# Moving the ELU's place, its use and the output store in a two-layer graph attention kernel

## The chip, the cores and the metric

The kernel runs on one core of a Trainium2 chip. The metric is the device time of one execution in microseconds; the kernel before takes 2168.01 us, the median of three runs (2161.31 to 2169.75). The engines named below are TensorE (PE), VectorE (DVE), ScalarE (ACT), GpSimd (POOL) and SyncE (SP), each with its own queue of instructions that run in order.

## The reference, cut to what matters

Two graph attention layers over 8192 nodes with 128 features; `adj` is an 8192 x 8192 matrix of int32 zeros and ones.

```python
h = jnp.maximum(_layernorm(x), 0.0)
x = x + _L0_gnn_ref(h, L0_gnn_W, L0_gnn_a, adj, 8192)
h = jnp.maximum(_layernorm(x), 0.0)
x = x + _L1_gnn_ref(h, adj, L1_gnn_W, L1_gnn_a)

def _L0_gnn_ref(input, W, a, adj, M):
    h = input @ W
    e = leaky_relu((h @ a_src)[:, None] + (h @ a_dst)[None, :], 0.2)
    valid = (adj > 0) & (h.sum(axis=1) != 0)[None, :]
    att = where(valid, softmax(where(valid, e, -1e9), axis=1), 0.0)
    L = valid.sum(axis=1)
    attention = where(att >= 1e-4, att, 0.0) * L[:, None]
    attention = where((att.max(axis=1) > 1e-4)[:, None], attention, 0.0)
    return elu(h + attention @ h)
```

The second layer is the same without the threshold, the count `L` and the ELU.

## The kernel before, in words

Each layer has a preparation (`prepare`: layer norm, h = input W, the exponentials of the scores) and then a fast path over all pairs of nodes. The change is in the first layer's fast path, `fast_path_0`.

Rows of the output are done in eight groups of 1024 (g = 0 to 7). For each group TensorE sums over 64 tiles of 128 source nodes (j = 0 to 63). VectorE forms a tile of weights, 128 x 1024, from the scores and the edges (`form_tile`, L903) into a ring of four buffers (`RING`), and TensorE multiplies it in eight matmuls into four PSUM banks (`sum_tile`, L910). VectorE waits for `summed` before it writes a buffer of the ring again; TensorE waits for `formed`.

The edges come from `adj`. A group has two chunks of 32 pieces, a piece being 128 x 1024 int32, half a megabyte. POOL loads the pieces with indirect DMAs into six buffers (`load_piece`, L197, `NA` = 6); it waits for `masked` before a buffer is loaded again. ScalarE turns each piece into bytes with a steep sigmoid (`mask_piece`, L206). A chunk has two halves of 16 pieces, each with its own pack buffer. VectorE transposes a half in four instructions (`turn_edges`, L219) into a ring of five edge blocks; SP also stores each block to DRAM for the second layer (`store_block`, L948). The transposes of a half wait until its 16 pieces are masked, and the first piece of a half waits until the fourth transpose of that half of the chunk before is done. Chunk c is masked and transposed while the tiles of chunk c - 1 are formed: chunk 2g + 1 during tiles 0 to 31 of group g, called the odd half here, chunk 2g + 2 during tiles 32 to 63, the even half. The places of the eight transposes among the 32 tiles of a half group are the keys of `turn_at` (15, 17, 19, 24, then 25, 27, 29, 31).

A group's result is finished while the next group is formed, in five steps of VectorE whose places are the keys of `finish_at`: the scales behind tile 5, two times four products of sums and scales plus h behind tiles 7 and 9 (these release `acc_read`), then the ELU's combination (step 3, L1059, which waits for `y_exp_ready`) and the addition of the residual (step 4, L1062, which releases `out_ready`). Between steps 2 and 3 ScalarE has to do the ELU's exponential: `elu(g)` waits for `acc_read`, does a Relu with the sign turned (L986) and an Exp (L988). Sigmoid and Exp need different tables, so a table load stands ahead of the Exp and another ahead of the next mask. `elu` stands in ScalarE's list of pieces behind a piece with a fixed number.

SP's list has, for each chunk, four block stores, and in each second chunk the store of the finished group (`store_out`, L952, which waits for `out_ready`) and the loads of the next residuals (`load_residuals`, L957 and L961). The number of edges in a row is summed once per group by a reduction on VectorE (L1091) and joined by TensorE behind tile 44.

Of the kernel before, what the change touches and what calls it, by code (L numbers as in the profile page):

```python
# [52 lines left out]
BK = 4  # L53
HALVES = 2
COLS = 2
# [20 lines left out]
def kernel_program(nc, x, adj, W0, a0, W1, a1, out):  # L76
# [15 lines left out]
    with ctx:  # L92
# [90 lines left out]
        def each_quarter():  # L183
            return [(b, slice(b * BP, (b + 1) * BP)) for b in range(BK)]
# [25 lines left out]
        def turn_number(chunk, h, s):  # L210
            return chunk * HALVES * SUBS + h * SUBS + s + 1
# [665 lines left out]
        def sums_of(g):  # L877

            four = bank(g % 2 * (G // 2), G // 2).rearrange("p (k c) -> p k c", c=256)
            return four[:, :, F]  # L880
# [33 lines left out]
        def tiles(ap):  # L914
            return ap.rearrange("p (t f) -> p t f", t=G)

        def fast_path_0(x_in, x_to):
# [27 lines left out]
            def sync_rows(sp):  # L945
                def store_block(block):
                    sp.wait_ge(turned, turn_number(block // SUBS, HALVES - 1, block % SUBS))
                    sp.dma_start(edgesT[block], edge_blocks[:, block % ER]).then_inc(edges_stored[block % ER], 16)  # L948

                def store_out(g):  # L950
                    sp.wait_ge(out_ready, g + 1)
                    sp.dma_start(out_view[g], tiles(ye)).then_inc(stored, 16)  # L952

                def load_residuals(g):
                    if g >= 1:
                        sp.wait_ge(acc_read, g)
                    sp.dma_start(tiles(hr), h_view[g]).then_inc(hr_loaded, 16)  # L957
                    if g >= 1:
                        sp.wait_ge(out_ready, g)
                    for b, rows in each_quarter():  # L960
                        sp.dma_start(tiles(xr)[rows], x_view[b, :, g * G:(g + 1) * G, :]).then_inc(xr_loaded, 16)  # L961

                load_r(sp, r_loaded, 0)
                for chunk in range(1, NG * COLS + 1):
                    for i in range(PIECES):
                        if i in (4, 7, 10, 13):
                            store_block((chunk - 1) * SUBS + (i - 4) // 3)
                        if chunk == 1 and i == 14:
                            load_r(sp, r_loaded, 1)
                            load_r(sp, r_loaded, 2)  # L970
                        if chunk % COLS == 0:
                            g = chunk // COLS - 1
                            if i == 15 and g >= 1:
                                store_out(g - 1)
                            if i == 16:
                                load_residuals(g)
                store_out(NG - 1)
                sp.wait_ge(stored, 16 * NG)
                for i in range(ER):
                    sp.wait_ge(edges_stored[i], 16 * len(range(i, NG * NSUB, ER)))  # L980

            def scalar_rows(act):
                def elu(g):

                    act.wait_ge(acc_read, g + 1)
                    nc.scalar.activation(ye, yy, ACT.Relu, scale=-1.0).then_inc(y_neg_ready, 1)  # L986
                    act.wait_ge(y_neg_ready, g + 1)
                    nc.scalar.activation(ye, ye, ACT.Exp, scale=-1.0).then_inc(y_exp_ready, 1)  # L988

                for chunk in range(1, NG * COLS):  # L990
                    for i in range(PIECES):
                        mask_piece(act, chunk * PIECES + i)
                        if chunk % COLS == 1 and chunk > 1 and i == BK * BK:
                            elu(chunk // COLS - 1)
                elu(NG - 1)

# [21 lines left out]
            def vector_rows(dve):  # L1018
                links = [0]

                def link(ins):

                    links[0] += 1
                    ins.then_inc(chain, 1)
                    dve.wait_ge(chain, links[0])

                def scales(g):
                    eight = slice(g * G, (g + 1) * G)
                    nc.vector.tensor_scalar(fl[:], r_col[:, eight], low_exp[:, 1:2], low_exp[:, 0:1],
                                            ALU.max, ALU.mult)  # L1030
                    dve.wait_ge(summed, (g + 1) * T)
                    link(nc.vector.tensor_scalar(inv[:], sums_of(g), SMALL, None, ALU.max))
                    nc.vector.scalar_tensor_tensor(at_risk[:, eight], sums_of(g), THR * 1.001, fl[:],
                                                   ALU.mult, ALU.is_gt)
                    link(nc.vector.reciprocal(inv[:], inv[:]))
                    dve.wait_ge(counted, g + 1)
                    link(nc.vector.tensor_tensor(inv[:], inv[:], counts_at(g), ALU.mult))
                    dve.wait_ge(hr_loaded, 16 * (g + 1))

                def scaled(g, k):  # L1040
                    cols = slice(k * F, (k + 1) * F)
                    return nc.vector.scalar_tensor_tensor(yy[:, cols], acc_tile(g, k)[:, 0:F], inv[:, k:k + 1],  # L1042
                                                          hr[:, cols], ALU.mult, ALU.add)

                def finish(g, step):
                    if step == 0:
                        scales(g)
                        if g >= 1:
                            dve.wait_ge(stored, 16 * g)
                    elif step == 1:  # L1050
                        for k in range(G // 2):
                            scaled(g, k)
                    elif step == 2:
                        for k in range(G // 2, G):
                            last = scaled(g, k)
                        last.then_inc(acc_read, 1)
                    elif step == 3:
                        dve.wait_ge(y_exp_ready, g + 1)
                        link(nc.vector.scalar_tensor_tensor(ye, ye, -1.0, yy, ALU.add, ALU.max))  # L1059
                    else:  # L1060
                        dve.wait_ge(xr_loaded, 16 * BK * (g + 1))
                        nc.vector.tensor_tensor(ye, ye, xr, ALU.add).then_inc(out_ready, 1)  # L1062

                finish_at = {5: 0, 7: 1, 9: 2, 34: 3, 36: 4}
                turn_at = {15: (0, 0), 17: (0, 1), 19: (0, 2), 24: (0, 3), 25: (1, 0), 27: (1, 1), 29: (1, 2), 31: (1, 3)}

                fold(h_folded, 0)
                dve.wait_ge(r_loaded[0], 16)
                for g in range(NG):
                    if g == 1:  # L1070
                        dve.wait_ge(r_loaded[1], 16)
                        dve.wait_ge(r_loaded[2], 16)
                    for j in range(T):
                        m = g * T + j
                        if j % SBT == 0:
                            dve.wait_ge(turned, turn_number(m // CT, HALVES - 1, j // SBT % SUBS))
                        if m >= RING:
                            dve.wait_ge(summed, m - RING + 1)
                        form_tile(g, j, wTs[m % RING]).then_inc(formed, 1)
                        if g == 0 and j % (T // FOLDS) == 0 and j < T - T // FOLDS:  # L1080
                            fold(h_folded, j // (T // FOLDS) + 1)
                        if g >= 1 and j in finish_at:
                            finish(g - 1, finish_at[j])
                        if m // CT + 1 < NG * COLS and j % CT in turn_at:
                            h, s = turn_at[j % CT]
                            block = (m // CT + 1) * SUBS + s
                            if block >= ER:
                                dve.wait_ge(formed, (block - ER + 1) * SBT)
                            turn_edges(dve, m // CT + 1, h, s)
                        if j == 38:  # L1090
                            nc.vector.tensor_reduce(quarter_counts[:], cnt[g % 2][:], AX.X, ALU.add)\  # L1091
                                .then_inc(quartered, 1)
                for step in range(5):
                    finish(NG - 1, step)

                dve.wait_ge(out_ready, NG)
                nc.vector.tensor_reduce(flag[:, 0:1], at_risk[:], AX.X, ALU.max)
# [212 lines left out]
```

## Time and profile before

| | us |
|---|---|
| median of three runs | 2168.01 |
| profiled execution | 2169.75 |
| its span | 2167.9 |
| PE busy (matmuls) | 1944.8 |
| VectorE busy | 1622.1 |
| ScalarE busy | 830.0 |
| POOL busy | 630.1 |

The page divides the span into 40 slices of some 54 us. In the first 22 the fast path of layer 0 and its preparation run, with all 16 DMA engines busy for nine tenths and ScalarE at seven to eight tenths; from slice 24 on the second layer runs, with TensorE at nine tenths, no ScalarE and little DMA. A busy TensorE is not TensorE at its peak, since the ends of matmuls are modelled; whether it waits is read from the list of waits.

### The profile page before, as it was taken

The numbers are of one execution on the slowest core, as the hardware profiler recorded it, in microseconds if no ns is written. First come the engines' busy times: TensorE is split into PE (matmuls) and PEld (weight loads), VectorE is DVE, ScalarE is ACT, GpSimd is POOL, SyncE is SP. The second block draws the span as 40 slices with busy tenths as digits, with TensorE's granted clock in tenths as the row PEclk, the third lists the DMA queues.
The fourth block names the chain that finished last, engine by engine and source line by source line (L and its number), as shares of the span: only waits on it lengthen the run. The fifth ranks groups of instructions, "written<-read, shape, count | busy, mean of one in ns | idle before, by whom it ended". The sixth has DMA issues, their size and how long they took to land. (4 is left out here: it accounts for less than half of the span.)

```text
span 2167.9 us, 38155 instructions
## 1 busy us (share of the span) xinstructions
PE 1944.8 (90%) x16852; PEld 1931.1 (89%) x16852; DVE 1622.1 (75%) x1877; ACT 830.0 (38%) x1212; POOL 630.1 (29%) x523
## 2 busy tenths in 40 slices
PE   0569999999898999999892699999999999999997
PEld 0468989999898999999892699999999999999997
DVE  4558877888787788878774677777777777777775
ACT  2957787877778777777601300000000000000000
POOL 3436566666666656665400000000000000000000
PEclk9789999999999999999996799999999999999998
DMA  7889999999999999999713422222232122222210
GB/s 195 272 338 362 357 317 346 344 372 352 338 353 322 340 340 365 342 356 357 271 35 90 159 106 79 98 78 79 78 98 78 65 92 79 98 77 80 79 59 12
DMA packets 156146, 447.47 MB, mean 206 GB/s; under 512 B 13504, under 2 KB 71232, under 8 KB 139328
## 3 DMA queue, kind: packets, MB, share of 16 engines
q0 software_dynamic: 73728, 268.47, 35.5%
q1 hardware_dynamic: 82240, 176.44, 23.0%
q8 instruction: 134, 2.20, 0.4%
q14 instruction: 44, 0.36, 0.0%
HBM read 365.04 MB, written 79.82 MB: 205 GB/s over the span
## 5 line engine op out<-in xcount | busy, mean ns | idle before, releaser
L910 PE MATMUL psum<-h_all,arena 128*128 128x129 f32 x16384 | 1867.9, 278 | 84.2 <-DVE arena L903 84.1
L910 PEld LDWEIGHTS psum<-h_all,arena 128*128 128x128 f32 x16384 | 1861.7, 194 | 89.2 <-DVE arena L903 62.9
L903 DVE SCALAR_TENSOR_TENSOR arena<-arena,rho_col 128x1024 f32<-128x1024 f32 x1024 | 1294.6, 1280 | 323.4 <-PE psum L910 313.1
L206 ACT ACTIVATE arena<-arena,half_step 128x1024 uint8<-128x1024 int32 x512 | 727.0, 1442 | 231.1 <-DMA arena<-in_adj_dram,piece_rows 227.5
L197 POOL DMA_INDIRECT arena<-in_adj_dram,piece_rows x512 | 621.0, 1213 | 430.6 <-ACT arena L206 362.0
L219 DVE STREAM_TRANSPOSE arena<-arena 128x1024 f32<-128x1024 f32 x128 | 157.8, 1236 | 115.8 <-ACT arena L206 115.8
L206 ACT ACTIVATION_READ_ACCUMULATOR arena<-arena,half_step 128x1 f32 x512 | 90.8, 177 | 0.0
L517 PE MATMUL psum<-ident,arena 128*128 128x128 f32 x128 | 27.1, 351 | 54.2 <-DVE arena L399 54.2
L517 PEld LDWEIGHTS psum<-ident,arena 128*128 128x128 f32 x128 | 21.1, 186 | 55.5 <-DVE arena L399 54.8
L525 PE MATMUL psum<-arena 128*128 128x131 f32 x256 | 46.5, 339 | 24.2 <-ACT arena L494 24.2
L525 PEld LDWEIGHTS psum<-arena 128*128 128x128 f32 x256 | 41.2, 242 | 29.4 <-ACT arena L494 29.2
L375 DVE BATCH_NORM_STATS2 arena<-arena 128x6 f32<-128x128 f32 x128 | 25.5, 276 | 25.9 <-DMA arena<-in_x_dram 22.4
L986 ACT ACTIVATE arena<-arena 128x1024 f32<-128x1024 f32 x8 | 8.4, 1046 | 77.3 <-DVE arena L1042 77.3
L399 DVE TENSOR_SCALAR arena<-arena 128x128 f32<-128x128 f32 x128 | 33.5, 342 | 0.3
L494 ACT ACTIVATE arena<-psum 128x512 f32<-128x512 f32 x32 | 19.5, 608 | 12.4 <-PE psum L517 12.2
L530 PE MATMUL psum<-ident,arena 128*128 128x128 f32 x2 | 0.9, 474 | 25.5 <-DMA a_three<-in_L_gnn_a_dram 25.5
L530 PEld LDWEIGHTS psum<-ident,arena 128*128 128x128 f32 x2 | 0.4, 183 | 25.5 <-DMA a_three<-in_L_gnn_a_dram 25.5
L206 ACT ACT_TABLE_LOAD x12 | 15.4, 1283 | 16.1 <-PEq L225 12.8
L480 ACT ACTIVATE h_all<-psum 128x512 f32<-128x512 f32 x32 | 19.3, 604 | 5.8 <-PE psum L525 4.8
L899 DVE TENSOR_TENSOR h_all<-h_all,D_col 128x1024 f32<-128x1024 f32 x16 | 19.5, 1218 | 0.0
L1042 DVE SCALAR_TENSOR_TENSOR arena<-psum,inv,arena 128x128 f32<-128x128 f32 x64 | 17.8, 342 | 0.0
L1207 DVE SCALAR_TENSOR_TENSOR arena<-mean_row,fl,arena 128x128 f32<-128x128 f32 x64 | 17.5, 347 | 0.3
(99 smaller groups left out, 166.7 us busy)
## 6 DMA issues: line engine op xcount, KB each, us to landing
edgesT<-arena SPq DMA_DIRECT2D x64, 1024.0 KB, 9.8
arena<-edgesT SPq DMA_DIRECT2D x64, 1024.0 KB, 4.8
arena<-in_adj_dram,piece_rows POOLq DMA_INDIRECT x512, 7.8
arena<-r_mid SPq DMA_DIRECT2D x2, 3072.0 KB, 22.5
arena<-in_x_dram SPq DMA_DIRECT2D x16, 256.0 KB, 9.1
h_mid<-h_all SPq DMA_DIRECT2D x16, 256.0 KB, 5.8
arena<-h_mid SPq DMA_DIRECT2D x8, 512.0 KB, 25.2
arena<-in_x_dram SPq DMA_DIRECT2D x32, 128.0 KB, 15.7
```

The costliest lines, as they stand in the source:

```text
L197: pool.indirect_dma_start(adj_in[n % NA], None, adj_pieces, bass.IndirectOffsetOnAxis(ap=piece_rows[:, column:column + 1], axis=0))\
L206: nc.scalar.activation(pack_bytes[h][:, k, a], adj_in[n % NA], ACT.Sigmoid, bias=half_step[:, 0:1], scale=STEEP, accum_out=cnt[g % 2][:, a ...
L219: nc.vector.transpose(edge_words[:, block % ER, h], pack_words[h][:, s * SBT:(s + 1) * SBT])\
L375: last = nc.vector.bn_stats(st[:, t, :], x_all[:, t, :])
L399: last = nc.vector.tensor_scalar(hn[:, t, :], x_all[:, t, :], mean[:, t:t + 1], rstd[:, t:t + 1], ALU.subtract, ALU.mult)
L480: nc.scalar.activation(h_all[:, tiles, 0:F], h_ps[q % 2][:, :, 0:F], ACT.Identity)\
L494: nc.scalar.activation(hnT[q % 2], hn_ps[q % 2], ACT.Relu, accum_out=hn_sums[:, q:q + 1])\
L517: last = nc.tensor.transpose(hn_ps[q % 2][:, i * P:(i + 1) * P], hn[:, q * QT + i, :], ident[:])
L525: last = nc.tensor.matmul(h_ps[q % 2][:, i, :], hnT[q % 2][:, i * P:(i + 1) * P], W_ext, start=True, stop=True)
L899: nc.vector.tensor_tensor(h_all[:, c, 0:F], h_all[:, c, 0:F], D[:, c].to_broadcast([P, T // FOLDS, F]), ALU.mult).then_inc(h_folded, 1)
L903: return nc.vector.scalar_tensor_tensor(wT.rearrange("p (k n) -> p k n", k=BK), r_of(g), rho_col[:, j:j + 1], edge_bytes[:, (g * NSUB + j ...
L910: last = nc.tensor.matmul(acc_tile(g, k), wT[:, k * P:(k + 1) * P], h_all[:, j, :], start=(j == 0 and k % 2 == 0), stop=(j == T - 1), skip ...
```

## The change

Four numbers change. In the ELU's list on ScalarE `elu` moves from behind piece 16 to behind piece 26 of the odd chunk. On VectorE finishing steps 3 and 4 move from behind tiles 34 and 36 to behind tiles 14 and 16, and the reduction of the counts from behind tile 38 to behind tile 36. On SP the output store moves ahead of the four block stores of its chunk. All waits on semaphores stay what they were.

```diff
--- before.py
+++ after.py
@@ -970,7 +970,7 @@
                             load_r(sp, r_loaded, 2)
                         if chunk % COLS == 0:
                             g = chunk // COLS - 1
-                            if i == 15 and g >= 1:
+                            if i == 2 and g >= 1:
                                 store_out(g - 1)
                             if i == 16:
                                 load_residuals(g)
@@ -990,7 +990,7 @@
                 for chunk in range(1, NG * COLS):
                     for i in range(PIECES):
                         mask_piece(act, chunk * PIECES + i)
-                        if chunk % COLS == 1 and chunk > 1 and i == BK * BK:
+                        if chunk % COLS == 1 and chunk > 1 and i == 26:
                             elu(chunk // COLS - 1)
                 elu(NG - 1)
 
@@ -1061,7 +1061,7 @@
                         dve.wait_ge(xr_loaded, 16 * BK * (g + 1))
                         nc.vector.tensor_tensor(ye, ye, xr, ALU.add).then_inc(out_ready, 1)
 
-                finish_at = {5: 0, 7: 1, 9: 2, 34: 3, 36: 4}
+                finish_at = {5: 0, 7: 1, 9: 2, 14: 3, 16: 4}
                 turn_at = {15: (0, 0), 17: (0, 1), 19: (0, 2), 24: (0, 3), 25: (1, 0), 27: (1, 1), 29: (1, 2), 31: (1, 3)}
 
                 fold(h_folded, 0)
@@ -1087,7 +1087,7 @@
                             if block >= ER:
                                 dve.wait_ge(formed, (block - ER + 1) * SBT)
                             turn_edges(dve, m // CT + 1, h, s)
-                        if j == 38:
+                        if j == 36:
                             nc.vector.tensor_reduce(quarter_counts[:], cnt[g % 2][:], AX.X, ALU.add)\
                                 .then_inc(quartered, 1)
                 for step in range(5):
```

On ScalarE, in the first layer's fast path, the rows from its start to the first ELU (L206 are masks, L986 Relu, L988 the table load for Exp):

```order
 L1247 COMPARE_AND_BRANCH
 L206 ACT_TABLE_LOAD
-L206 ACTIVATE arena,cnt<-arena,half_step 128x1024 x81
+L206 ACTIVATE arena,cnt<-arena,half_step 128x1024 x91
 L986 ACTIVATE arena<-arena 128x1024
 L988 ACT_TABLE_LOAD
```

The ELU comes ten masks later; the 64 masks between two ELUs stay 64.

On VectorE before, from the second four products of a group's finish (L1042, behind tile 9) on, L903 being tiles, L219 transposes, L1059 and L1062 finishing steps 3 and 4:

```order
L1042 SCALAR_TENSOR_TENSOR arena<-psum,inv,arena 128x128 x4
L903 SCALAR_TENSOR_TENSOR arena<-arena,rho_col 128x1024 x6
L219 STREAM_TRANSPOSE arena<-arena 128x8x128
L903 SCALAR_TENSOR_TENSOR arena<-arena,rho_col 128x1024 x2
L219 STREAM_TRANSPOSE arena<-arena 128x8x128
```

And the same place with the change:

```order
L1042 SCALAR_TENSOR_TENSOR arena<-psum,inv,arena 128x128 x4
L903 SCALAR_TENSOR_TENSOR arena<-arena,rho_col 128x1024 x5
L1059 SCALAR_TENSOR_TENSOR arena<-arena 128x1024
L903 SCALAR_TENSOR_TENSOR arena<-arena,rho_col 128x1024
L219 STREAM_TRANSPOSE arena<-arena 128x8x128
L903 SCALAR_TENSOR_TENSOR arena<-arena,rho_col 128x1024
L1062 TENSOR_TENSOR arena<-arena 128x1024
L903 SCALAR_TENSOR_TENSOR arena<-arena,rho_col 128x1024
L219 STREAM_TRANSPOSE arena<-arena 128x8x128
```

Steps 3 and 4 stand ahead of the first and the second transpose; the eight transposes behind them keep their tiles.

On SP with the change, one group of the first layer (L948 block stores, L952 output store, L957 and L961 residual loads); before, the eight block stores stood together and L952 behind them:

```order
L948 DMA edgesT<-arena 128x8192 x4
L952 DMA x_mid<-arena 128x8x128
L948 DMA edgesT<-arena 128x8192 x4
L957 DMA arena<-h_mid 128x8x128
L961 DMA arena<-in_x_dram 32x8x128 x4
```

The output store stands between the two times four block stores, and the residual loads follow the second four at once.

## Rows read from the trace of the kernel before

**Rows 1.** The page: its span, and the chain that ended last, by line

```profile
span 2167.9 us, 38155 instructions
...
PE psum L910 40%; DVE arena L903 1%; DVE arena L1214 1%; DVE arena L1207 1%; DMA arena<-r_mid 0%; DVE inv L1202 0%; DVE fl L1200 0%; DVE inv L1201 0%; SPq L1246 0%; SPq L1148 0%; DVEq L1258 0%; SPq L1247 0%
```

**Rows 2.** The list of waits: us in total, times, longest

```profile
POOL arena L197 <- ACT arena L206: 362.0, 302, 22.3
...
ACT arena L206 <- DMA arena<-in_adj_dram,piece_rows: 227.5, 198, 6.7
DVE arena L219 <- ACT arena L206: 115.8, 19, 10.4
PE psum L910 <- DVE arena L903: 84.1, 25, 10.1
ACT arena L986 <- DVE arena L1042: 77.3, 1, 77.3
...
DVE arena L1059 <- ACT arena L988: 3.5, 1, 3.5
```

**Rows 3.** Timeline of ScalarE, group 3, first half: start us, length us, engine, line

```profile
498.93 1.41 ACT L206 ACTIVATE arena<-arena,half_step 128x1024 uint8<-128x1024 int32 x1
...
534.39 1.04 ACT L986 ACTIVATE arena<-arena 128x1024 f32<-128x1024 f32 x1
535.45 1.28 ACT L988 ACT_TABLE_LOAD   x1
536.75 1.06 ACT L988 ACTIVATE arena<-arena 128x1024 f32<-128x1024 f32 x1
537.82 1.28 ACT L206 ACT_TABLE_LOAD   x1
...
551.62 1.45 ACT L206 ACTIVATE arena<-arena,half_step 128x1024 uint8<-128x1024 int32 x1
...
562.35 1.42 ACT L206 ACTIVATE arena<-arena,half_step 128x1024 uint8<-128x1024 int32 x1
```

**Rows 4.** Timeline of VectorE, the same half group and one transpose of the next

```profile
532.27 1.28 DVE L903 SCALAR_TENSOR_TENSOR arena<-arena,rho_col 128x1024 f32<-128x1024 f32 x1 [0.50 <-PE psum L910]
...
551.41 1.24 DVE L219 STREAM_TRANSPOSE arena<-arena 128x1024 f32<-128x1024 f32 x1
...
562.55 1.25 DVE L219 STREAM_TRANSPOSE arena<-arena 128x1024 f32<-128x1024 f32 x1 [8.68 <-ACT arena L206]
...
574.27 3.63 DVE L903 SCALAR_TENSOR_TENSOR arena<-arena,rho_col 128x1024 f32<-128x1024 f32 x3
577.82 1.22 DVE L1059 SCALAR_TENSOR_TENSOR arena<-arena 128x1024 f32<-128x1024 f32 x1
...
617.66 1.24 DVE L219 STREAM_TRANSPOSE arena<-arena 128x1024 f32<-128x1024 f32 x1
```

**Rows 5.** Timeline of ScalarE: shortest and longest odd chunk, piece 0 to ELU

```profile
376.18 1.42 ACT L206 ACTIVATE arena<-arena,half_step 128x1024 uint8<-128x1024 int32 x1
...
410.74 1.05 ACT L986 ACTIVATE arena<-arena 128x1024 f32<-128x1024 f32 x1
...
626.29 1.43 ACT L206 ACTIVATE arena<-arena,half_step 128x1024 uint8<-128x1024 int32 x1
...
663.93 1.04 ACT L986 ACTIVATE arena<-arena 128x1024 f32<-128x1024 f32 x1
```

**Rows 6.** Windows: length, busy PE, PEld, DVE, ACT, POOL, clock, DMA share, GB/s

```profile
533.90:553.10 19.20, 19.20 (x175) 19.20 (x174) 17.46 (x15) 19.14 (x26) 12.93 (x11) 1.00 0.81 265
598.70:619.30 20.60, 20.60 (x187) 20.60 (x186) 17.71 (x16) 16.25 (x25) 14.05 (x12) 1.00 1.03 325
1072.00:1077.70 5.70, 5.70 (x26) 5.70 (x27) 5.70 (x5) 0.00 (x0) 0.00 (x0) 0.50 0.80 329
```

**Rows 7.** Timeline of ScalarE: first and last of the seven ELUs, six groups apart

```profile
284.84 1.04 ACT L986 ACTIVATE arena<-arena 128x1024 f32<-128x1024 f32 x1
...
1041.77 1.04 ACT L986 ACTIVATE arena<-arena 128x1024 f32<-128x1024 f32 x1
```

## The prediction

> **What bounds the kernel now.** I read first the page's chain of the work that ended last: TensorE's L910 with VectorE's L1214 and L1207 [rows 1], which are the second layer's finishing lines. No line of that layer is touched, so the question is what sets the pace of the first layer's eight groups. The list of waits answers it [rows 2]. ScalarE's mask activations (L206) wait for nothing but adjacency pieces from DMA (227.5 us in all, no row with VectorE as releaser); VectorE's transposes (L219) wait for those masks (115.8 us in 19 waits); TensorE's matmuls wait for VectorE's formed tiles (84.1 us in 25 waits). So the order is DMA, ScalarE, VectorE, TensorE, and POOL, which issues the pieces, is held by ScalarE's six buffers (362.0 us). Two more rows of that list matter: ScalarE waited at an ELU once only (77.3 us) and VectorE waited for an ELU once only (3.5 us). Both are the ELU of the last group, which is outside the loops and stays. The seven ELUs inside cost no wait at all today.
>
> Then one group closely, the fourth (g = 3). In the ACT row of the timeline [rows 3] piece 0 of chunk 7 starts at 498.93, the ELU sits behind piece 16 from 534.39 to 537.81 (Relu 1.04, table load 1.28, Exp 1.06), a second table load ends at 539.10, piece 26 is masked at 553.07, and chunk 8 begins at 562.35. In the DVE row [rows 4] tile j = 14 is formed by 533.55, the fourth transpose of the first half starts at 551.41, the fifth waits 8.68 us for ScalarE and starts at 562.55, the half group ends at 574.27, and only at 577.82 is the ELU's result used, 40 us after it was there. That slack is what the change spends.
>
> **The change part by part.** *ELU behind piece 26, its use behind tile 14.* Nothing is added or removed. POOL's queue holds only the pieces and is held by ScalarE as before. Without the ELU between, ten more pieces are masked after 534.39. Their pace has two bounds: 1.39 us (ten pieces that follow the pause, 539.1 to 553.07, when the ring had filled during the pause) [rows 3], and DMA at the throughput of rows 6, 325 GB/s in a stretch where it is fully busy, 1.6 us for a piece of 0.52 MB. I take 1.5, 15.0 us, and add the ELU's 3.42: its Exp now ends at 534.39 + 18.4 = 552.8. VectorE comes to its use at 533.55. **The wait is 19 us, in a place where there was none.** Behind it on VectorE's queue stand tile 15, all eight transposes of the half group and every later tile; TensorE has at most four formed tiles left, at 1.78 us each (a tile of 1.28 us and the 0.50 us that VectorE waits for TensorE ahead of it) [rows 4], so it runs dry some 6 us into the wait.
>
> *What VectorE does after the wait.* Without waits four transposes and six tiles take 11.7 us (562.55 to 574.27) and a tile alone 1.21 (three in 3.63) [rows 4], so a transpose is 1.12. Up to the end of the fourth transpose VectorE has ten tiles, four transposes and two finishing steps of 1.22 us: 12.1 + 4.5 + 2.4 = 19.0 us. Then tile 25 and the 11.7 us: 12.9. From the end of Exp to the end of the half group that is 31.9 us for 17 tiles, which TensorE would do in 30.3, so it regains nothing there.
>
> *The wait that goes.* The 8.68 us at the fifth transpose [rows 4] disappears, since ScalarE's last piece is then masked at about 552.8 + 1.3 + 5 x 1.4 = 561, before VectorE arrives at 573. In its place ScalarE is now the one to wait: piece 0 of the next chunk overwrites what the fourth transpose reads, so it starts at 552.8 + 19.0 = 571.8 instead of 562.35. One group: the half ends 18.4 + 31.9 = 50.3 us behind piece 16 instead of 574.27 - 534.39 = 39.9, **10.4 us late**.
>
> *The next half.* From 574.27 the fourth transpose of the even half ends 44.6 us later (617.66 + 1.2) [rows 4], paced by TensorE. ScalarE's even chunk took 63.9 us (562.35 to 626.29) [rows 3, 5] and limited that half; now it starts with all six buffers landed, because DMA goes on while ScalarE waits about 10 us. I take it that four of the six pieces were still to land, 6 us of DMA at 1.5 each (bounds: none and six, 0 and 9): 57.9 us. Measured from the end of Exp, ScalarE is through at 19.0 + 57.9 = 76.9 and VectorE's transpose at 31.9 + 44.6 = 76.5: a tie, so the even half's wait for ScalarE goes as well and part of the loss is won back.
>
> *The odd chunk.* From piece 0 to the end of piece 16: 34.6 us at the shortest, 37.6 at the longest of the six chunks between the first and the last ELU [rows 5], 35.5 in group 3. I take 36, less 1 for pieces landed ahead: 35.
>
> *The sum.* One cycle from piece 16 to piece 16: 18.4 + 31.9 + 44.6 + 35 = 129.9 us. Before it was (1041.77 - 284.84) / 6 = 126.2 [rows 7]. Six cycles: 6 x 3.7 = 22.2 us. The last of the seven ELUs adds its 10.4 us once, with no even chunk behind it; TensorE paces the rest of the layer. Together **+32.6 us**. The profiled execution took 2169.75 us (span 2167.9 [rows 1]), 1.7 above the median of the three runs; 2168.0 + 32.6 = 2200.6, forecast 2200.
>
> *The output store and residual loads on SP.* The store waits for the same finishing step, now at tile 16, and is ahead of the four edge stores, which wait for transposes at tiles 25 to 31; so SP is held by nothing that it was not held by, and the residual loads move from behind tile 36 to behind tile 31, five tiles earlier. The bytes are the same. Bounds: nothing, if they fall into ScalarE's wait, or 7 x 1.5 us = 10 us either way, if a store as long as a piece now meets a stretch in which DMA is full, or leaves one. I take nothing.
>
> *The count reduction, tile 38 to 36.* One short reduction, two tiles earlier, read by TensorE at tile 44: nothing, hidden by the ring of tiles.
>
> *TensorE's clock.* After a wait TensorE comes back at half clock: in the stretch from 1072.0 to 1077.7, behind a gap of 7 us, the granted clock was 0.50 [rows 6], the 1.2 GHz level. That took half of 5.7 us, 2.9. With seven gaps of some 13 us, bounds are 0 and 7 x 2.9 = 20 us. I take 0: VectorE's 17 tiles after the wait leave TensorE 31.9 - 30.3 = 1.6 us, its ring of four holds the rest, and the even half begins with the ring as it does today behind its own gaps. The same clock loss is already in the before. The Trainium skill ("TensorE: Matmul & The Clock Gate", section on HAM oscillation) holds that a wait in the loop that lets the array idle makes each following burst start cold, paid once per wait; the trace agrees on the gap before 1072.0. By that rule alone the time would be 2200.6 + 20, about 2221 us.
>
> *The table load.* The two loads around the ELU take 1.28 us each and Exp starts 0.02 us behind the first [rows 3]. The Trainium skill ("ScalarE: Activation LUTs", section on what a table load costs) puts a drain of 1.38 us beside every load; here the rows show none between load and Exp, and the measurement decides. With it each cycle would be 1.4 us longer, about 2210 us.
>
> **The rivals.** *No catching up (2245 us).* If the pieces landed during ScalarE's wait save nothing, because DMA was going to be full anyway, the even chunk keeps its 63.9 us, ScalarE is 6.4 us behind VectorE in every cycle, and piece 16 comes 36 behind piece 0 instead of 35: 32.6 + 6 x 7.4 = 77. For it: DMA is busy with a share of 1.03 in the even half [rows 6]. Against: in the odd half the share is 0.81, so a pause of ScalarE does empty the queue; the six buffers exist for that.
>
> *ScalarE gets ahead (2163 us, no change).* If VectorE becomes the slower chain, ScalarE is held at both halves and starts each odd chunk with six landed pieces: 30 us instead of 35, and pieces at 1.39: cycle 17.3 + 31.9 + 44.6 + 30 = 123.8, which makes 6 x -2.4 + 9.3 = -5. For it: the tie above. Against: an even half in which ScalarE would have to be over 6 us ahead, where rows give it none.
>
> *Faster (2143 us).* DMA is what the layer waits for, and today it loses (1 - 0.81) x 19.2 = 3.6 us per group to the ELU's pause [rows 6]. If the pause at piece 26 falls where the queue is full anyway, and VectorE's 19 us are covered by TensorE's tiles, 7 x 3.6 = 25 us come back. It decides from the point at which Exp ends less than 6 us behind tile 14; the rows put it 19 behind, so this needs pieces at 0.2 us each and is very unlikely.
>
> **How the numbers follow.** My forecast, with its clock and pace variants, has 0.80; no catching up 0.10; ScalarE ahead 0.07; faster 0.03. The forecast's own ends: 1.39 us for a piece and 34.6 - 1 for the odd chunk give 6 x 1.2 + 9.3 = 16.5, so 2184; 37.6, a pace of 1.6 and 20 us of clock give 6 x 7.3 + 11.4 + 20 = 75, so 2243, which meets the rival. Both ends together are unlikely; 2182 to 2238 holds 8 in 10. Half a percent is 10.8 us, about what a measurement of this kernel tells from none (three runs lie 8.4 us apart): slower by more than that 0.90, within it 0.07, faster 0.03.
>
> **What would show it.** Right, if the waits list L1059 behind L988 some eight times with 100 to 125 us in all (19 in the first such group, some 16 later); if the transposes' wait for L206 falls to under a third of 115.8 us; if L206 waits for transposes some six times 8 to 12 us; if TensorE has seven gaps of 9 to 16 us in the odd halves and none above 2 us in the even ones; and if the spacing of the Relus is 128 to 132 us. Wrong, if Exp ends before tile 14, if the even halves keep their wait for L206, or if the second layer's tiles change.

## The result and the profile after

The changed kernel takes 2233.7 us, the median of four runs (2227.14 to 2237.49); the kernel before, 2168.88. The ratio is 1.0303, with a 95% interval from 1.0266 to 1.034: slower by 3.0%, some 65 us. The forecast was slower by 32.6 us. The direction and the place are those of the forecast, the size is twice as large and lies nearer to the rival "no catching up" (+77) than to the forecast itself.

The page of the changed kernel, its span, busy times and the page's rows of 40 slices for TensorE, TensorE's clock and DMA:

```profile
span 2238.8 us, 38155 instructions
PE 1939.0 (87%) x16852; PEld 1925.8 (86%) x16852; DVE 1620.5 (72%) x1877; ACT 827.4 (37%) x1212; POOL 613.6 (27%) x523
PE   0569969799696997969797579999999999999997
PEclk9789989899898998989899789999999999999998
DMA  7899979989799898979930252222222122222210
```

All busy times are within 1% of those before (POOL's within 3%); only waiting was added. In the first layer's slices DMA now falls to 7 and 8 once per group, and TensorE to 6 and 7.

The list of waits of the changed kernel, over the whole span (us in total, times, longest), which answers to [rows 2]:

```profile
POOL arena L197 <- ACT arena L206: 440.5, 324, 22.5
...
ACT arena L206 <- DMA arena<-in_adj_dram,piece_rows: 226.2, 191, 6.1
PE psum L910 <- DVE arena L903: 157.1, 20, 19.4
DVE arena L1059 <- ACT arena L988: 149.6, 8, 22.6
...
ACT arena L206 <- DVE arena L219: 65.0, 6, 10.8
...
DVE arena L219 <- ACT arena L206: 42.5, 10, 10.4
```

The wait for Exp is there: 149.6 us in eight waits, where there were 3.5 in one. The wait of ScalarE for a transpose is there too, 65.0 us in six, which the list before does not have at all. The transposes' wait for ScalarE fell from 115.8 to 42.5. ScalarE's wait for DMA is what it was (227.5 before).

One odd half of the changed kernel, group 3, in ScalarE's timeline (start, length, engine, line), which answers to [rows 3]:

```profile
557.44 1.43 ACT L206 ACTIVATE arena<-arena,half_step 128x1024 uint8<-128x1024 int32 x1
...
574.56 1.04 ACT L986 ACTIVATE arena<-arena 128x1024 f32<-128x1024 f32 x1
575.62 1.28 ACT L988 ACT_TABLE_LOAD   x1
576.91 1.06 ACT L988 ACTIVATE arena<-arena 128x1024 f32<-128x1024 f32 x1
...
584.80 1.43 ACT L206 ACTIVATE arena<-arena,half_step 128x1024 uint8<-128x1024 int32 x1
...
597.07 1.45 ACT L206 ACTIVATE arena<-arena,half_step 128x1024 uint8<-128x1024 int32 x1 [10.79 <-DVE arena L219]
...
657.02 1.45 ACT L206 ACTIVATE arena<-arena,half_step 128x1024 uint8<-128x1024 int32 x1 [0.17 <-DMA arena<-in_adj_dram,piece_rows]
```

And VectorE's timeline of the same stretch, which answers to [rows 4]:

```profile
554.09 1.28 DVE L903 SCALAR_TENSOR_TENSOR arena<-arena,rho_col 128x1024 f32<-128x1024 f32 x1 [0.50 <-PE psum L910]
578.00 1.23 DVE L1059 SCALAR_TENSOR_TENSOR arena<-arena 128x1024 f32<-128x1024 f32 x1 [22.62 <-ACT arena L988]
...
595.74 1.24 DVE L219 STREAM_TRANSPOSE arena<-arena 128x1024 f32<-128x1024 f32 x1
...
609.77 2.44 DVE L903 SCALAR_TENSOR_TENSOR arena<-arena,rho_col 128x1024 f32<-128x1024 f32 x2
...
653.20 1.24 DVE L219 STREAM_TRANSPOSE arena<-arena 128x1024 f32<-128x1024 f32 x1
...
656.96 1.25 DVE L219 STREAM_TRANSPOSE arena<-arena 128x1024 f32<-128x1024 f32 x1 [1.30 <-ACT arena L206]
```

Read them in turn. Piece 16 ends when piece 17 starts, at 557.44. The ten pieces take 17.1 us and the ELU 3.4, so Exp ends at 577.97. VectorE has stood 22.62 us behind tile 14. From there it works without a gap: the fourth transpose ends some 19.0 us later and the half group 31.8 us later, at 609.77. ScalarE had masked its last piece at 586.23 and waits 10.79 us for that fourth transpose. From 597.07 its even chunk takes 59.95 us, to 657.02 (63.9 before), and the even half's fifth transpose still waits 1.30 us for it.

TensorE in the same stretch, with the rows that show its gap:

```profile
554.78 6.42 PE L910 MATMUL psum<-h_all,arena 128*128 128x129 f32 x56
580.60 11.66 PE L910 MATMUL psum<-h_all,arena 128*128 128x129 f32 x82 [19.40 <-DVE arena L903]
```

Its four formed tiles carry it to 561.2, and then it idles 19.4 us.

### The profile page after: what moved, and what is told of

It is laid out like the page before. It is cut to its first block and busy times, and to the rows that moved or that the text cites. A ratio compares the mean times of both kernels' runs of the same rounds, so it can differ in the third digit from the quotient of the medians.

```text
span 2238.8 us, 38155 instructions
## 1 busy us (share of the span) xinstructions
PE 1939.0 (87%) x16852; PEld 1925.8 (86%) x16852; DVE 1620.5 (72%) x1877; ACT 827.4 (37%) x1212; POOL 613.6 (27%) x523
## 5 line engine op out<-in xcount | busy, mean ns | idle before, releaser
L910 PEld LDWEIGHTS psum<-h_all,arena 128*128 128x128 f32 x16384 | 1858.8, 194 | 161.9 <-DVE arena L903 136.3
L903 DVE SCALAR_TENSOR_TENSOR arena<-arena,rho_col 128x1024 f32<-128x1024 f32 x1024 | 1292.4, 1279 | 322.1 <-PE psum L910 311.7
L206 ACT ACTIVATE arena<-arena,half_step 128x1024 uint8<-128x1024 int32 x512 | 724.7, 1440 | 294.4 <-DMA arena<-in_adj_dram,piece_rows 226.2
L197 POOL DMA_INDIRECT arena<-in_adj_dram,piece_rows x512 | 604.5, 1181 | 503.8 <-ACT arena L206 440.5
L219 DVE STREAM_TRANSPOSE arena<-arena 128x1024 f32<-128x1024 f32 x128 | 157.4, 1233 | 42.5 <-ACT arena L206 42.5
L1059 DVE SCALAR_TENSOR_TENSOR arena<-arena 128x1024 f32<-128x1024 f32 x8 | 9.8, 1225 | 149.6 <-ACT arena L988 149.6
L206 ACT ACTIVATION_READ_ACCUMULATOR arena<-arena,half_step 128x1 f32 x512 | 90.8, 177 | 0.0
L986 ACT ACTIVATE arena<-arena 128x1024 f32<-128x1024 f32 x8 | 8.3, 1041 | 87.6 <-DVE arena L1042 87.6
L206 ACT ACT_TABLE_LOAD x12 | 15.4, 1283 | 16.1 <-PEq L225 12.8
L1042 DVE SCALAR_TENSOR_TENSOR arena<-psum,inv,arena 128x128 f32<-128x128 f32 x64 | 17.8, 342 | 0.0
## 6 DMA issues: line engine op xcount, KB each, us to landing
arena<-in_x_dram SPq DMA_DIRECT2D x32, 128.0 KB, 17.1
```

Of the source, the lines that this page charges most:

```text
L197: pool.indirect_dma_start(adj_in[n % NA], None, adj_pieces, bass.IndirectOffsetOnAxis(ap=piece_rows[:, column:column + 1], axis=0))\
L206: nc.scalar.activation(pack_bytes[h][:, k, a], adj_in[n % NA], ACT.Sigmoid, bias=half_step[:, 0:1], scale=STEEP, accum_out=cnt[g % 2][:, a ...
L219: nc.vector.transpose(edge_words[:, block % ER, h], pack_words[h][:, s * SBT:(s + 1) * SBT])\
L903: return nc.vector.scalar_tensor_tensor(wT.rearrange("p (k n) -> p k n", k=BK), r_of(g), rho_col[:, j:j + 1], edge_bytes[:, (g * NSUB + j ...
L910: last = nc.tensor.matmul(acc_tile(g, k), wT[:, k * P:(k + 1) * P], h_all[:, j, :], start=(j == 0 and k % 2 == 0), stop=(j == T - 1), skip ...
```

## The experiments

Each kernel ran beside the kernel before on the same chip; the first four share one set of its runs (2163.96 us), the second four another (2165.02).

**Theory.** The loss is VectorE's wait for Exp, handed on: the fourth transpose comes late, ScalarE cannot start the next chunk, and DMA, which can load only six pieces ahead, stands still. **Rivals.** The early store and residual loads collide with the pieces; or the loss is TensorE's idle time; or ScalarE's pause behind piece 26 costs DMA time by itself.

### The ELU moved alone

```diff
-                        if chunk % COLS == 1 and chunk > 1 and i == BK * BK:
+                        if chunk % COLS == 1 and chunk > 1 and i == 26:
```

against the kernel before.

> The kernel before with one edit: the ELU behind piece 26; its use stays behind tiles 34 and 36, the output store and the reduction where they were. Theory (the loss is VectorE's wait for Exp behind tile 14, handed on to ScalarE and DMA): Exp ends some 19 us behind piece 16, VectorE comes to its use over 40 us behind it, so no wait, and 2160 to 2175 us. Rival (ScalarE's pause at piece 26 itself costs DMA time, as it empties the queue at a worse moment): 10 us or more above before, 2180 to 2200.

Measured: 2170.87 us, ratio 1.0039 (1.0027 to 1.0052). The wait for Exp is back to 3.5 us in one. So the pause at its new place costs some 7 us of the 65 (6 to 11 by the interval), inside what was expected and below the rival's 2180 us. The cycle, from the end of one odd chunk's piece 16 to the next one's, is that of before in the trace (126.2 us). But the profiled execution was the fastest of the six, 2164.19 us, so where the 7 us of the others lie was not found.

### The ELU put back, the rest of the change left

```diff
-                        if chunk % COLS == 1 and chunk > 1 and i == 26:
+                        if chunk % COLS == 1 and chunk > 1 and i == BK * BK:
```

against the changed kernel.

> The changed kernel with the ELU put back behind piece 16; early use (tiles 14 and 16), early store and early residual loads stay. Theory of the wait: VectorE waits some 4 us per group for Exp, less than the 6 us that TensorE has in its ring, and the half group still ends with ScalarE's last piece, so 2163 to 2178 us. Rival (the early store and residual loads collide with the pieces, and that is what kept the even half from winning back time): most of the loss stays, above 2190.

Measured: 2175.48 us, ratio 1.0047 (1.0032 to 1.0062). The list of waits of this kernel:

```profile
DVE arena L1059 <- ACT arena L988: 36.7, 8, 5.9
DVE arena L219 <- ACT arena L206: 87.6, 18, 10.4
```

The early use alone makes VectorE wait some 5 us per group, and most of that only takes the place of the wait at the transposes (115.8 before). The early store and residual loads, all of them present here, leave over 50 of the 65 us unexplained: the first rival fell. The late ELU costs 7 us alone, the early use with the early store and loads 12, and all together 65.

### The output store put back

```diff
-                            if i == 2 and g >= 1:
+                            if i == 15 and g >= 1:
```

against the changed kernel.

> The changed kernel with the output store put back behind the block stores of its chunk; ELU and use stay late and early. Theory of the wait: no difference from the changed kernel within 6 us, 2228 to 2240. Rival (the store ahead of the block stores collides): at least 20 us are won back, below 2214.

Measured: 2231.75 us, ratio 1.0309 (1.0271 to 1.0348). The interval is nearly that of the changed kernel (1.0266 to 1.034): no difference of the store's place is clear of the noise.

### The use behind tiles 20 and 22

```diff
-                finish_at = {5: 0, 7: 1, 9: 2, 14: 3, 16: 4}
+                finish_at = {5: 0, 7: 1, 9: 2, 20: 3, 22: 4}
```

against the changed kernel.

> The changed kernel with the ELU's use behind tiles 20 and 22 instead of 14 and 16, that is behind the third transpose and not ahead of the first. VectorE still waits for Exp, some 8 to 10 us per group. Theory (the loss runs through ScalarE, which cannot start the next chunk before the fourth transpose, and through DMA, which stands still meanwhile): the fourth transpose now ends some 9 us behind Exp, just as ScalarE is through with its chunk, so ScalarE's waits for transposes all but vanish and the time is 2165 to 2185. Rival (the loss is TensorE's time without tiles, whoever waits): about half of the waiting stays and so half of the loss, 2195 to 2215.

Measured: 2177.6 us, ratio 1.0065 (1.0042 to 1.0089). The list of waits of this kernel:

```profile
PE psum L910 <- DVE arena L903: 87.6, 25, 10.0
DVE arena L1059 <- ACT arena L988: 62.8, 8, 10.9
ACT arena L206 <- DVE arena L219: 1.9, 6, 0.3
```

VectorE still waits 62.8 us for Exp, but ScalarE's wait for transposes is 1.9 us instead of 65.0, and some 50 of the 65 us are gone. Three transposes now stand ahead of the waiting instruction, and of what stands behind it up to the fourth only four tiles and two finishing steps. The rival's 2195 us or more fell. TensorE's waits are at 87.6 us, close to the 84.1 of before [rows 2]; that they go when the loss goes does not tell cause from effect.

### The ELU behind piece 21

```diff
-                        if chunk % COLS == 1 and chunk > 1 and i == 26:
+                        if chunk % COLS == 1 and chunk > 1 and i == 21:
```

against the changed kernel.

> The changed kernel with the ELU behind piece 21, five pieces sooner; use behind tiles 14 and 16. Theory: Exp ends 5 x 1.6 + 3.4 = 11.4 us behind piece 16, the half group 31.9 later, 43.3 behind it, against 39.4 before and 51.3 in the changed kernel: 3.9 us per group instead of 11.9, of which up to 2 are won back in the even half, so 6 x 2 + 4 = 16 to 27 us above before, 2180 to 2191. Rival (the loss grows with VectorE's wait from its first microsecond): 11 of 19 us of wait, so some 38 us above before, 2200.

Measured: 2180.77 us, ratio 1.0063 (1.0039 to 1.0086), at the lower end of the theory's range and 19 us below the rival. The list of waits:

```profile
DVE arena L1059 <- ACT arena L988: 96.9, 8, 15.2
ACT arena L206 <- DVE arena L219: 12.1, 6, 2.5
```

VectorE waits 65% as long as in the changed kernel (96.9 of 149.6), ScalarE 19% as long (12.1 of 65.0), and the loss is some 16 of 65 us, a quarter. Of the two waits the loss goes with ScalarE's. It does not go to nothing with it: some 12 us stay with the ELU put back, where ScalarE waits for no transpose, and 14 with the use behind tile 20, where it waits 1.9 us in all.

### The residual loads put into the time in which DMA stands still

```diff
-                            if i == 16:
+                            if i == 3:
                                 load_residuals(g)
```

against the changed kernel.

> The changed kernel with the residual loads (1 MB per group) put directly behind the output store on SP, so that they are issued behind tile 16, while ScalarE waits for the fourth transpose, and not behind the last block store. Theory (while ScalarE waits, DMA stands still, because only six buffers can be loaded ahead, and that lost DMA time is what the even half cannot win back): 1 MB moves into the idle time, each even chunk gets about 3 us shorter, and the time falls 10 to 22 us below the changed kernel, to about 2217. Rival (the even chunk is paced by the burst of block stores, or by ScalarE, and not by lost DMA time): as the changed kernel within 5 us.

Measured: 2221.94 us, ratio 1.0255 (1.0222 to 1.0288), against 1.0303 (1.0266 to 1.034) of the changed kernel. That is 0.5%, some 10 us less, at the small end of what was expected, and the two intervals overlap, so the time alone does not decide between the theory and its rival (within 5 us); the traces do. ScalarE still waits 64.9 us for transposes, but its even chunk is shorter: 58.8 us on the mean of six, from piece 0 to the next chunk's piece 0, where the changed kernel needs 61.3 and the kernel before 62.5. That is 6 x 2.5 = 15 us, of which longer odd chunks take some back (37.0 to the end of piece 16 instead of 36.3). The part of the loads' time that moved into ScalarE's wait is won in the even chunk: DMA time that stood still can be used.

### The block stores issued later

```diff
                         if i in (4, 7, 10, 13):
+                            if i == 4 and chunk % COLS == 0 and 2 < chunk < NG * COLS:
+                                sp.wait_ge(masked, chunk * PIECES + 10)
                             store_block((chunk - 1) * SUBS + (i - 4) // 3)
```

against the changed kernel.

> The changed kernel with one wait added on SP: the block stores of the odd half are issued only when ScalarE has masked piece 9 of the even chunk. Question: is the lead of the six pieces that landed ahead lost in the burst of stores that follows? If the burst alone loses it, and DMA time is to be had for the pieces in its stead, pieces 6 to 9 come at 1.4 to 1.6 us each instead of 4 and the chunk ends 3 to 6 us sooner: 2195 to 2215 us. If the loss is DMA time that stood still before the burst, the stores only land on later pieces: the chunk is as long as before, 2226 to 2242 us.

Measured: 2241.42 us, ratio 1.0344 (1.0309 to 1.0379), inside the second range. Pieces 6 to 9 do come quickly now: piece 9 starts 12.7 us behind piece 0 on the mean of six even chunks, where the changed kernel has 22.7 and the kernel before 22.8. But by the start of piece 16 that is down to 34.4 against 36.3, and the chunk takes 62.6, against 61.3. So the burst of stores is not what loses the lead: moved elsewhere, the stores, and the residual loads that stand behind them on SP, take the same time from other pieces.

### The ELU where pieces come slowly

The kernel before with the ELU in the even chunk and its use later:

```diff
-                        if chunk % COLS == 1 and chunk > 1 and i == BK * BK:
-                            elu(chunk // COLS - 1)
+                        if chunk % COLS == 0 and chunk > 2 and i == 7:
+                            elu(chunk // COLS - 2)
+                elu(NG - 2)
                 elu(NG - 1)
...
-                finish_at = {5: 0, 7: 1, 9: 2, 34: 3, 36: 4}
+                finish_at = {5: 0, 7: 1, 9: 2, 40: 3, 42: 4}
```

> The kernel before with the ELU moved into the even chunk, behind its piece 7, where ScalarE waits over 2 us for each piece during the burst of block stores, and its use behind tiles 40 and 42; the ELU of group 6 stands behind the last chunk. Theory (the ELU's pause costs DMA time where pieces come fast and nothing where they come slowly): the odd chunk is through 2 to 4 us sooner and the even one no later, 6 x 2 to 6 x 4 us: 2143 to 2157 us. Rival (the pause only shifts the same pieces, which DMA sets): 2163 to 2172.

Measured: 2153.32 us, ratio 0.9946 (0.9923 to 0.9968): 12 us faster than the kernel before, the one version that beats both. The time is inside the theory's range and below its rival's, but the theory's steps hold only in part. From the end of piece 16 to the next chunk the odd chunk takes 24.9 us instead of 27.4, as expected; the even chunk takes 65.1 instead of 62.5, which was not, and that cancels it. The 1.3 us per cycle that remain (124.8 against 126.2), 8 us in six, lie between the odd chunk's piece 0 and the end of its piece 16 (34.8 against 36.3), where nothing was moved. The last group, whose ELU stands behind all pieces, gives 4 more.

## Why the prediction was right in its direction and wrong in its size

*What held.* The wait arises where the forecast put it, seven times, and is passed to ScalarE at the next chunk six times with 10.8 us each (8 to 12 forecast). VectorE's work behind it was worked out as 31.9 us and measured 31.8 on the mean of seven; the even half up to its fourth transpose, 44.6 and 44.7. TensorE's clock was granted at 0.50, the 1.2 GHz level, in the 3 us behind each of the seven gaps, and still these two terms did not grow, so 0 was the right choice for it. The rule of the Trainium skill ("TensorE: Matmul & The Clock Gate", section on HAM oscillation) that each burst behind a wait starts cold showed in the clock and not in the time. Exp started 0.01 us behind its table load (575.62 + 1.28 to 576.91), so no drain was added there. The store's place took and gave nothing clear of the noise; the new place of the residual loads and of the count reduction was not tried by itself.

*What failed: the step called "the next half" and the end of "the odd chunk".* The cycle was to be 129.9 us and is 136.1 on the mean of six. By terms: from the end of piece 16 to the end of Exp 19.4 instead of 18.4, since the ten pieces took 1.6 us each and not 1.5; from the even half's fourth transpose to piece 0 of the odd chunk 3.9 instead of nothing (the working had 0.4, 76.9 against 76.5, and the sum left it out); from piece 0 to the end of piece 16 36.3 instead of 35. The first is an upper bound that the prediction had; the other two, 5.2 of the 6.2 us, are one mistake. I took it that DMA goes on while ScalarE waits, so that six landed pieces put the even chunk 6 us ahead (57.9 us instead of group 3's 63.9) and its wait would vanish. It took 61.3 on the mean, against 62.5 before: 1.2 us ahead. Of the 10.4 us that each odd half was to lose, 6.7 were to be won back; it lost some 12, and 2 were won back. The 6.2 us come six times; with 1 us more in the last group that is 38 us, the difference between the forecast's 32.6 and the 71 by which the two profiled executions differ. That 2233.7 us still lies within the stated 2182 to 2238 is in part luck: 20 us of the upper end were for the clock, which cost nothing, and the even chunk, where the loss arose, was not varied in it.

*What the runs showed in its place.* The six pieces were landed, but the seventh could not be asked for: its load needs the buffer that ScalarE frees. So the DMA engines worked on for most of ScalarE's wait, on the pieces still to land and on the output store, and then stood still until new loads and the block stores came, almost 3 us behind the wait's end. Windows of the changed kernel, ScalarE's wait, the 10 us behind it, and the standstill that lies in both (length, busy times of the engines, clock, DMA share, GB/s):

```profile
586.20:597.10 10.90, 10.90 (x100) 10.90 (x99) 10.90 (x11) 0.11 (x3) 2.76 (x3) 1.00 0.63 224
597.10:607.10 10.00, 10.00 (x92) 10.00 (x91) 10.00 (x9) 9.58 (x13) 6.43 (x6) 1.00 0.62 180
594.20:599.80 5.60, 5.60 (x52) 5.60 (x51) 5.60 (x6) 2.73 (x4) 0.93 (x1) 1.00 0.01 3
```

That is 0.37 x 10.9 + 0.38 x 10 = 7.8 us of DMA time lost, most of it in the 5.6 us of the third row; before, the 10 us behind this chunk's start had a share of 0.92. Each of the six even chunks has such a stretch around its start, 2.7 to 6.5 us without one DMA packet under way; the kernel before has none there, and with the residual loads put there the longest is 2.1. And on the mean of six even chunks piece 5 starts 6.9 us behind piece 0 instead of 10.5, but piece 9 comes when it came before (at 22.7 and 22.8). The balance of the six cycles, from the end of the first piece 16 to the end of the last, as one window of the kernel before:

```profile
284.80:1041.80 757.00, 714.11 (x6210) 711.82 (x6209) 616.76 (x578) 582.17 (x795) 479.92 (x385) 0.97 0.97 346
```

And as one window of the changed kernel, in the same columns:

```profile
286.10:1102.80 816.70, 709.89 (x6199) 707.91 (x6199) 613.85 (x576) 579.69 (x793) 461.20 (x384) 0.93 0.91 320
```

DMA was busy 757.0 x 0.97 = 734 us and 816.7 x 0.91 = 743 us, the same work to about 1%; 23 us and 74 us were left unused. The shares have two digits, so each of these is good to 4 us: some 51 of the 60 us by which the six cycles grew are unused DMA time. The same window of the other kernels leaves 15 us unused with the ELU in the even chunk, 23 with the use behind tile 20, 31 with the ELU behind piece 21, 56 with the residual loads early and 82 with the stores later, an order that is also that of their times. By itself this is no proof, since a longer cycle with the same work must have more idle time; that the residual loads shortened the chunk when put into it, and that moving the stores did not, is what speaks for it. The rival "no catching up" named the right terms, an even chunk near its old length and piece 16 some 36 us behind piece 0, and half the reason: it counted on a queue that is full. It was full from 607.1 us on (shares of 0.94 to 1.07 up to the chunk's end), and stood empty up to 599.8.

*Of the signs that were named in advance* these missed: the waits for Exp sum to 149.6 us (100 to 125), TensorE's longest gap is 19.4 us (9 to 16) and one gap of an even half is 2.1 (none above 2), the Relus are 136.3 us apart (128 to 132), and the transposes kept 42.5 us of their wait (under 39). The long gap, the waits and the spacing follow from the 6.2 us: ScalarE reaches piece 26 that much later than forecast, while VectorE reaches tile 14 by its own pace. The transposes' wait is the sign of the step that failed: the even halves kept a wait for L206 in each of the six cycles, 15.4 us in all, and that they would keep it was named as a sign of being wrong.

*Open.* The 7 us of the late ELU alone were not located, nor the 12 and 14 us that the early use and the use behind tile 20 cost with next to no wait of ScalarE, nor why the even chunk grew by 2.6 us with the ELU in it. Whether a seventh buffer would have won back time was not tried; the kernel's `arena` has no room for one.

## What to carry to other kernels

A wait moved to another engine costs what it hands on to the chain that sets the pace, not its own length: 63 us of VectorE's waiting came with 14 us of loss when 2 us of it reached ScalarE, 97 with 16 when 12 did, and 150 with 65 when 65 did. Here transfers set the pace and six buffers limited how far they ran ahead; a pause of 10.8 us was longer than that, and the landed buffers gave back 1.2 us of even chunk where 6 had been counted. A pause of the consumer that has to be somewhere can be tried where its inputs come slowly anyway: here that gave 12 us, though not by the steps expected.

## What the runs showed of the hardware that was not expected

The granted clock of TensorE was 0.71 and 0.54 on the mean of the two stretches around the gap of 19.4 us, a mixture of its levels of 1.2 and 2.4 GHz, and yet VectorE's 17 tiles behind it took 31.8 us, the time worked out without any wait for TensorE. These are the windows of the changed kernel in which the gap ends:

```profile
557.50:574.60 17.10, 3.70 (x34) 3.51 (x32) 0.00 (x0) 13.98 (x22) 10.31 (x11) 0.71 0.91 308
574.60:586.20 11.60, 5.61 (x30) 5.61 (x31) 8.17 (x7) 11.54 (x16) 4.05 (x4) 0.54 0.76 248
```

The half clock behind a gap cost no time here, where VectorE delivered the work no faster. The DMA share of the same rows falls from 0.91 to 0.76 in the stretch that begins with ScalarE's pause for the ELU: the pause behind piece 26 leaves DMA time unused as the one behind piece 16 did (0.81 [rows 6]).
